# Key stacks with interleaved partition rows, one wide query projection, and head folding in 32-row products behind a weighted sum

**Profile.** One profiled execution on the slowest core, in us unless ns is written; L12 is line 12 of the kernel. 1 busy time (PEld: TensorE's weight loads), 2 busy tenths in 40 slices (PEclk: granted clock), 3 DMA queues, 4 the chain that ended last, 5 costly groups with the idle time before them and its releaser, 6 DMA issues.

```text
span 406.2 us, 8794 instructions; the slowest of 8 cores (398.0 to 406.2 us)
## 1 busy us (share of the span) xinstructions
PE 372.5 (92%) x3352; PEld 321.0 (79%) x3352; DVE 265.3 (65%) x694; ACT 225.9 (56%) x558; POOL 75.9 (19%) x128
## 2 busy tenths in 40 slices
PE   1998866999988999969999989999999999999997
PEld 0687645888667886758876877789889999999997
DVE  3637852657857578646678485656635959878971
ACT  1614754435867347744376647564644686567550
POOL 0342245022281213722024010000000000000000
PEclk9999988899999999989999999999999889899999
DMA  7979996290881906907439806420503776653000
GB/s 169 322 173 265 237 232 196 52 219 3 192 215 26 210 11 135 265 9 160 84 71 247 249 11 200 139 75 0 187 24 111 262 246 210 210 203 108 3 0 28
DMA packets 25818, 58.47 MB, mean 144 GB/s; under 512 B 4144, under 2 KB 16560, under 8 KB 25648
## 3 DMA queue, kind: packets, MB, share of 16 engines
q1 hardware_dynamic: 25072, 57.57, 51.9%
q10 hardware_dynamic: 704, 0.33, 0.3%
HBM read 37.95 MB, written 0.26 MB: 94 GB/s over the span
## 4 chain that ended last, share of the span: by engine, by line
PE 66%; DMA 13%; SPq 12%; issue 3%; DVE 3%; ACT 2%; POOL 0%; ACTq 0%; DVEq 0%
PE bank L361 14%; PE bank L1440 10%; PE bank L1401 10%; DMA stack<-KT_low 10%; SPq L264 8%; PE bank L413 7%; PE bank L898 4%; PE bank L433 4%; PE bank L963 4%; SPq L254 3%; PE bank L399 2%; DMA raw_wv<-in_wv 2%; PE bank L1423 2%; PE bank L1383 2%; PE bank L925 2%
## 5 line engine op out<-in xcount | busy, mean ns | idle before, releaser
L657 DVE CUSTOM_DVE_ANT_0 probs<-bank,bias 128x400 f32<-128x400 f32 (+2 forms) x128 | 70.9, 570 | 35.5 <-PE bank L399 35.0
L413 PE MATMUL bank<-ident,probs 128*128 128x128 f32 (+1 forms) x416 | 68.1, 286 | 9.9 <-ACT probs L567 9.9
L567 ACT ACTIVATE probs<-probs,neg_max 128x802 f32<-128x802 f32 x64 | 61.6, 964 | 22.7 <-DVE neg_max L662 22.7
L413 PEld LDWEIGHTS bank<-ident,probs 128*128 128x128 f32 (+1 forms) x416 | 48.0, 143 | 24.6 <-ACT probs L567 12.1
L399 PE MATMUL bank<-stack,QS 96*128 96x400 f32 (+1 forms) x128 | 46.0, 394 | 5.2 <-DVE top L657 4.4
L535 ACT COPY PT<-bank 128x512 f32<-128x512 f32 x64 | 33.7, 527 | 26.5 <-PE bank L413 25.8
L433 PE MATMUL bank<-PT,V 128*32 128x128 f32 (+1 forms) x832 | 37.6, 283 | 4.1 <-ACT PT L535 3.8
L535 DVE COPY PT<-bank 128x512 f32<-128x512 f32 x48 | 32.9, 686 | 7.5 <-PE bank L413 7.1
L553 ACT ACTIVATE KT_high<-bank,bk 128x400 fp32r<-128x400 f32 (+1 forms) x32 | 18.8, 595 | 32.6 <-PE bank L361 21.1
L323 POOL TENSOR_TENSOR QS<-queries,pairmask 96x128 fp32r<-96x128 f32 x32 | 14.2, 463 | 120.3 <-PE bank L399 119.6
L1481 ACT ACTIVATE h_raw<-bank,b 128x256 f32<-128x256 f32 x56 | 24.3, 503 | 22.1 <-PE bank L1401 16.2
(11 more groups left out here) (147 smaller groups left out, 871.1 us busy)
## 6 DMA issues: line engine op xcount, KB each, us to landing
raw_w<-in_w SPq DMA_DIRECT2D x16, 1024.0 KB, 6.6
stack<-KT_high SPq DMA_DIRECT2D x64, 200.2 KB, 4.2
stack<-KT_low SPq DMA_DIRECT2D x32, 200.2 KB, 4.3
bias<-in_bias SPq DMA_DIRECT2D x8, 800.5 KB, 12.3
raw_c<-in_ctxT SPq DMA_DIRECT2D x8, 401.0 KB, 5.6
raw_c<-in_ctxT SPq DMA_DIRECT2D x8, 400.0 KB, 8.6
a_wo<-in_a_wo SPq DMA_DIRECT2D x1, 2048.0 KB, 8.9
a_wq<-in_a_wq SPq DMA_DIRECT2D x1, 1536.0 KB, 9.5
```

What stands on the lines that cost most here:

```text
L413: last = nc.tensor.transpose(turn_bank[r][0:n, (t % 2) * D + i * P:(t % 2) * D + (i + 1) * P], probs[a % 2][:, i, t * P:t * P + n], ident[ ...
L567: nc.scalar.activation(probs[r][:, i, at:to], probs[r][:, i, at:to], ACT.Exp, bias=neg_max[r][:, i:i + 1], accum_out=total[r][:, i, half:h ...
L657: nc.vector.tensor_tensor_reduce(probs[r][:, i, at:at + n], score_bank[m % 2][:, 0:n], bias[:, 2 * a + i, at:at + n], 1.0, LOWEST, ALU.add ...
```

**Starting point.**

| what | before |
|---|---|
| median of 3 executions | 406.19 us (405.64 to 408.46) |
| profiled execution: its time, its span | 407.98 us, 406.2 us |
| spans of the 8 cores | 398.0 to 406.2 us |
| TensorE matmul busy | 372.5 us, 92% |
| VectorE, ScalarE busy | 265.3 us, 225.9 us |
| chain that ended last: TensorE, DMA, SyncE's queue | 66%, 13%, 12% |
| of it the copies into `stack` (DMA, then issuing at L264) | 10%, 8% |

**Reference program.**

```python
# x: (32, 64, 256), context: (32, 1601, 256), bias: (1, 16, 64, 1601); 16 heads of 16
def cross_attention(inputs_q, inputs_kv, bias, wq, bq, wk, bk, wv, bv, wo, bo):
    q = jnp.einsum('bld,dhk->blhk', inputs_q, wq) + bq
    k = jnp.einsum('bld,dhk->blhk', inputs_kv, wk) + bk
    v = jnp.einsum('bld,dhk->blhk', inputs_kv, wv) + bv
    q = q / jnp.sqrt(HEAD_DIM)
    attn = softmax(jnp.einsum('bqhd,bkhd->bhqk', q, k) + bias, axis=-1)
    ctx = jnp.einsum('bhqk,bkhd->bqhd', attn, v)
    return jnp.einsum('bqhd,hdf->bqf', ctx, wo) + bo

x = x + cross_attention(layernorm(x), context, ...)
x = x + gated_attention(layernorm(x), ...)
x = x + experts(layernorm(x), ...)
```

**Patch.**

- The columns of `wk` and the entries of `bk` are laid out so that row 4r+j of a block of `KT` is row r of pair j. The rows of one pair lie four apart, and its three copies go to rows 4r, 4r+1 and 4r+2 of `stack`. Rows 4r+3 are zeroed once at the start, one half of `stack` by VectorE and one by GpSimd.
- The queries take the same rows. ScalarE spreads `wq` four times into `wq_wide`, and a pair of heads is projected for all 128 rows with 2 matmuls instead of 6. The score matmul and GpSimd's operations on the queries take 128 rows; `pairmask` says which part a row holds.
- `fold_heads` takes eight matmuls with 32 rows of output instead of four with 64, and stands directly behind `weigh`, instead of in `beside`.

```diff
         def stack_keys(u, i):
...
-            rows = slice((2 * (a % 2) + i) * PR, (2 * (a % 2) + i + 1) * PR)
             for n, part in enumerate((KT[0], KT[0], KT[1])):
-                sp.dma_start(stack[n * PR:(n + 1) * PR, u % 2, i, :].bitcast(F32),
-                             part[rows, :].bitcast(F32)).then_inc(stacked[u % 2][i], 16)
+                sp.dma_start(stack[n::QH, u % 2, i, :].bitcast(F32),
+                             part[2 * (a % 2) + i::QH, :].bitcast(F32)).then_inc(stacked[u % 2][i], 16)
...
         def project_queries(p):
             for k in range(KC):
-                for n in range(STACK_PARTS):
-                    last = nc.tensor.matmul(queries_to(p)[n * PR:(n + 1) * PR, :], wq[:, k, p * PR:(p + 1) * PR], xnT[:, k, :],
-                                            start=(k == 0), stop=(k == KC - 1))
+                last = nc.tensor.matmul(queries_to(p), wq_wide[:, k, p * P:(p + 1) * P], xnT[:, k, :],
+                                        start=(k == 0), stop=(k == KC - 1))
...
-            nc.tensor.matmul(score_bank[m % 2][:, 0:n], QS[u % 2][0:SR, i, :, :], stack[0:SR, u % 2, i, at:at + n],
+            nc.tensor.matmul(score_bank[m % 2][:, 0:n], QS[u % 2][:, i, :, :], stack[:, u % 2, i, at:at + n],
...
         def fold_heads(b, a):
             pe.wait_ge(out_read, unit(b, a) + 1)
-            for h in range(QH):
-                last = nc.tensor.matmul(out_bank[a % 2][(h % 2) * LQ:(h % 2 + 1) * LQ, D + (h // 2) * HD:D + (h // 2 + 1) * HD],
-                                        raw_out[a % 2][:, h % 2, :], fold[:, h, :], start=True, stop=True)
+            for i in range(2):
+                for g in range(P // PR):
+                    h, half = 2 * i + g * PR // LQ, slice(g * PR % LQ, g * PR % LQ + PR)
+                    last = nc.tensor.matmul(out_bank[a % 2][g * PR:(g + 1) * PR, D + i * HD:D + (i + 1) * HD],
+                                            raw_out[a % 2][:, h % 2, half], fold[:, h, :], start=True, stop=True)
...
         def beside(b, a, f):
             u = unit(b, a)
-            if f == FOLD_AT and u:
-                fold_heads((u - 1) // NQ, (u - 1) % NQ)
...
             weigh(*first)
             weigh(*second)
+            for b, a, f in (first, second):
+                if f == FOLD_AT and unit(b, a):
+                    fold_heads((unit(b, a) - 1) // NQ, (unit(b, a) - 1) % NQ)
             turn_ahead(*second)
             beside(*second)
...
         act.dma_start(wq[:, :, :], dram["wq"].rearrange("(k p) n -> p k n", p=P)).then_inc(wq_loaded, 16)
...
+        act.wait_ge(wq_loaded, 16)
+        for k in range(KC):
+            nc.scalar.copy(wq_wide[:, k, :].rearrange("d (m n) -> d m n", n=QH),
+                           wq[:, k, :].rearrange("d (m n) -> d m n", n=1).to_broadcast([P, D, QH])).then_inc(wq_spread, 1)
...
+        nc.gpsimd.memset(stack[:, 1, :, :].bitcast(F32), 0.0).then_inc(stack_zeroed, 1)
...
+        nc.vector.memset(stack[:, 0, :, :].bitcast(F32), 0.0).then_inc(stack_zeroed, 1)
         dve.wait_ge(x_loaded, 16)
...
     c = np.ascontiguousarray
+    by_row = lambda v: v.reshape(*v.shape[:-1], KC, QH, PR).swapaxes(-1, -2)
-        "wk": a["L0_xattn_wk"].reshape(D, D),
+        "wk": by_row(a["L0_xattn_wk"].reshape(D, D)).reshape(D, D),
```

More of the change, by code:

```diff
@@ L30 @@
 PR = 2 * HD
-SR = 3 * PR
 NU = B * NQ
@@ L163, in cross_attention @@
     V = [sb(late, f"V{r}", [P, ST, D]) for r in range(2)]
+    probs_at = late.at
     probs = [sb(late, f"probs{r}", [P, 2, S]) for r in range(2)]
@@ L170, in cross_attention @@
     by_query = sb(late, "by_query", [P, NPAIR, HD])
-    fold, pairmask = sb(late, "fold", [P, QH, HD]), sb(late, "pairmask", [P, 2, LQ])
+    fold, pairmask = sb(late, "fold", [P, QH, HD]), sb(late, "pairmask", [P, 2, 2, LQ])
     bk, bv, bq = sb(late, "bk", [P, KC]), sb(late, "bv", [P, 2]), sb(late, "bq", [P, NPAIR])
@@ L177, in cross_attention @@
     stats, mv, std = sb(late, "q_stats", [P, NT, 6]), sb(late, "q_mv", [P, NT, 2]), sb(late, "q_std", [P, NT])
-    wq = sb(keep.starting, "wq", [P, KC, D])
+    wq, wq_wide = sb(keep.starting, "wq", [P, KC, D]), sb(Region(probs_at, keep.late.end), "wq_wide", [P, KC, QH * D])
     xn, xnT = sb(keep.starting, "q_xn", [P, NT, D]), sb(keep.starting, "q_xnT", [P, KC, TOK])
@@ L191, in cross_attention @@
     p_filled, k_high, p_kept = sem("c_projected"), sem("k_high"), sem("c_projection_kept")
+    stack_zeroed, wq_spread = sem("stack_zeroed"), sem("wq_spread")
     stacked = [[sem(f"stacked{r}_{i}") for i in range(2)] for r in range(2)]
@@ L258, in stack_keys @@
             b, a = u // NQ, u % NQ
+            if u == 0:
+                sp.wait_ge(stack_zeroed, 2)
             sp.wait_ge(p_kept, projected(b, ("k", a // 2, NCOL - 1)))
@@ L310, in stack_queries @@
             r, u = a % 2, unit(b, a)
-            low = slice(PR, 2 * PR)
-            q = lambda rows, i: queries[rows, 2 * a + i:2 * a + i + 1, b * LQ:(b + 1) * LQ].to_broadcast([rows.stop - rows.start, 2, LQ])
+            q = lambda i: queries[:, 2 * a + i:2 * a + i + 1, b * LQ:(b + 1) * LQ].to_broadcast([P, 2, LQ])
             if u >= 2:
@@ L322, in stack_queries @@
             for i in range(2):
-                nc.gpsimd.tensor_tensor(QS[r][0:SR, i, :, :], q(slice(0, SR), i), pairmask[0:SR, :, :], ALU.mult).then_inc(qs_high, 1)
+                nc.gpsimd.tensor_tensor(QS[r][:, i, :, :], q(i), pairmask[:, 1, :, :], ALU.mult).then_inc(qs_high, 1)
             pool.wait_ge(qs_high, 2 * u + 2)
             for i in range(2):
-                nc.gpsimd.tensor_tensor(raw_q[low, i, :, :], q(low, i), pairmask[low, :, :], ALU.mult).then_inc(raw_ready, 1)
+                nc.gpsimd.tensor_tensor(raw_q[:, i, :, :], q(i), pairmask[:, 0, :, :], ALU.mult).then_inc(raw_ready, 1)
             pool.wait_ge(raw_ready, 2 * u + 2)
             for i in range(2):
-                nc.gpsimd.tensor_tensor(QS[r][low, i, :, :], raw_q[low, i, :, :], QS[r][low, i, :, :].bitcast(F32),
+                nc.gpsimd.tensor_tensor(QS[r][:, i, :, :], raw_q[:, i, :, :], QS[r][:, i, :, :].bitcast(F32),
                                         ALU.subtract).then_inc(qs_ready, 1)
@@ L333, in gpsimd @@
         pool.wait_ge(half_ready, 1)
+        nc.gpsimd.memset(stack[:, 1, :, :].bitcast(F32), 0.0).then_inc(stack_zeroed, 1)
+        pool.wait_ge(stack_zeroed, 1)
         layer_norm_root(pool, nc, std, keep.minus_half, chain, std_ready)
@@ L494, in tensor @@
         last.then_inc(xT_filled, 1)
-        pe.wait_ge(wq_loaded, 16)
+        pe.wait_ge(wq_spread, KC)
         pe.wait_ge(xT_kept, 1)
@@ L557, in keep_queries @@
             act.wait_ge(q_filled, 2 * (p // 2) + 2)
-            nc.scalar.activation(queries[0:SR, p, :], queries_to(p)[0:SR, :], ACT.Identity,
-                                 bias=bq[0:SR, p:p + 1], scale=float(HD) ** -0.5).then_inc(q_kept, 1)
+            nc.scalar.activation(queries[:, p, :], queries_to(p), ACT.Identity,
+                                 bias=bq[:, p:p + 1], scale=float(HD) ** -0.5).then_inc(q_kept, 1)
         def exponentials(b, a, i, half):
@@ L600, in scalar @@
         act.dma_start(bq[:, :], dram["bq"]).then_inc(q_loaded, 16)
-        act.dma_start(pairmask[:, :, :], dram["pairmask"]).then_inc(mask_loaded, 16)
+        act.dma_start(pairmask[:, :, :, :], dram["pairmask"]).then_inc(mask_loaded, 16)
+        act.wait_ge(wq_loaded, 16)
+        for k in range(KC):
+            nc.scalar.copy(wq_wide[:, k, :].rearrange("d (m n) -> d m n", n=QH),
+                           wq[:, k, :].rearrange("d (m n) -> d m n", n=1).to_broadcast([P, D, QH])).then_inc(wq_spread, 1)
         act.wait_ge(xT_filled, 1)
@@ L1658, in laid_out @@
     repeated = lambda v: np.broadcast_to(v.reshape(1, -1), (P, v.size))
-    rows = np.arange(P) % PR // HD
+    rows, part = np.arange(P) // QH // HD, np.arange(P) % QH
+    by_row = lambda v: v.reshape(*v.shape[:-1], KC, QH, PR).swapaxes(-1, -2)
     query = np.arange(P) % LQ
@@ L1666, in laid_out @@
         "wq": a["L0_xattn_wq"].reshape(D, D),
-        "wk": a["L0_xattn_wk"].reshape(D, D),
+        "wk": by_row(a["L0_xattn_wk"].reshape(D, D)).reshape(D, D),
         "wv": a["L0_xattn_wv"].reshape(D, D),
-        "bq": np.tile(a["L0_xattn_bq"].reshape(NPAIR, PR).T, (P // PR, 1)),
-        "bk": a["L0_xattn_bk"].reshape(KC, P).T,
+        "bq": np.repeat(a["L0_xattn_bq"].reshape(NPAIR, PR).T, QH, axis=0),
+        "bk": by_row(a["L0_xattn_bk"].reshape(D)).reshape(KC, P).T,
         "bv": a["L0_xattn_bv"].reshape(NPAIR, 2, HD).transpose(0, 2, 1).reshape(P, 2),
@@ L1688, in laid_out @@
         "ident": np.eye(P, dtype=f),
-        "pairmask": np.repeat((rows[:, None] == np.arange(2)[None, :]).astype(f), LQ, axis=1).reshape(P, 2, LQ),
+        "pairmask": np.repeat(np.stack([(rows[:, None] == np.arange(2)[None, :]) & (part < n)[:, None] & (part >= m)[:, None]
+                                        for m, n in ((0, 3), (1, 2))], axis=1).astype(f), LQ, axis=2).reshape(P, 2, 2, LQ),
```

**After the run.** Change in run time: -5.6%.

| | before | after |
|---|---|---|
| median, measured together | 407.32 us | 384.62 us (384.27 to 384.87) |
| ratio to before, 95% interval | | 0.9438 (0.9384 to 0.9493) |
| spans of the 8 cores in the profiled execution | 398.0 to 406.2 us | 378.2 to 383.1 us |
| TensorE busy, idle (slowest core) | 372.5, 33.7 us | 359.2, 23.9 us |

A forecast was written before the change was run, and what follows sets the result against it. TensorE was taken as nearly always busy, except for waits on key-stack copies at the turns between batch elements. 406.2 - 5.0 (copies) - 0.8 (query projections) gave about 400.4 us, with 393 to 407 holding it 8 times in 10.

The forecast's parts named there:

- The gain forecast for the copies: Copies into the key stacks at the turns between batch elements: spreading their rows over all partitions saves 5.0 us.
- the other side: Copies held by queueing and memory traffic give nothing back, folding adds some 3 us: 409 us; slower by over 1%, 0.13.
- the 2.8 us of one alone: Landing time of a key-stack copy with the engines to itself; the three on the chain exceed it by 19.9 us.
- three stretches: Around turns between batch elements, TensorE idles 6.42, 3.24 and 4.30 us while waiting for copies into the key stacks.
- The third: Share of the 13.96 us at the turns expected back, 5 us, as copies still queue behind the context's load.
- The cap: TensorE's idle time around the turns between batch elements, 13.96 us together, limits what quicker copies can gain.
- The sum: Whole kernel: 406.2 less 5.0 for the copies and 0.8 for the query projections, about 400.4 us.
- The query projection: At the start, six products shrink to two: of 1.86 us on the chain perhaps 0.8 us goes.
- Folding: Folding products double but no longer switch the shape between others; set at zero.
- Zeroing the stacks and spreading the query weights: At the start, this work falls into the wait for the first loads and costs nothing counted.

**Why the prediction was wrong.**

The direction was right, and so was the place of the gain: 384.6 us after 407.3, where 400.4 had been predicted with 393 to 407 as the range. The gain forecast for the copies, 5.0 us, was a quarter of what they brought.

**The main cause is the place of the rows in the copies into the key stacks.** With the copies put back into blocks of 32 neighbouring rows, and all else as changed, the kernel took 405.8 us: 21.2 of the 22.7 us went. A copy then took 4.3 us to land (median), and 2.4 us with its rows four apart over all 128 partitions; the median of its packets of 6408 bytes took 505 ns, and 251 ns spread. With the rows two apart, over 64 partitions, a copy took 4.3 us again, a packet 504 ns and the kernel 403.5 us. So the other side, that queueing and not the place of the rows holds the copies, did not come. The Trainium skill, SBUF — State Buffer, section Door 1: The DMA port swizzle, says that a transfer's rate depends on how many of the 16 ports its partitions reach, that 32 neighbouring partitions and the 64 of one half both reach 8, and that all 128 reach 16; by its formula, an estimate, rows four apart reach all 16. The traces agree: 505, 504 and 251 ns a packet. That count of ports does not tell why a copy read four apart and written to a block took 8.4 us, twice as long as one with blocks at both ends.

**The step that failed is the sizing of the copies, at about 5 us.** It ran: the copies on the chain exceed the 2.8 us of one alone by 19.9 us, the idle time in three stretches caps the gain at 13.96 us, and a third of that comes back because the copies still queue behind the context's load. Four parts of it were wrong.

- What a copy needs alone. The 2.8 us were taken as a floor, and the gain was looked for only where copies compete. But the median packet of a copy became twice as quick, 251 ns after 505, and the quickest landing fell from 2.8 to 2.1 us. The median one, 2.4 us, lies below the supposed floor.
- The third. In stretches of the same lengths around the same copies TensorE was idle for 6.0 us afterwards, so 7.9 of the 13.96 us came back. The load in the way did stay as it was: all but the copies took 119.3 us on each DMA engine before and 118.6 us afterwards. The copies themselves fell from 91.6 to 48.5 us.
- The cap. Idle time was taken as all there was to win, though the prediction itself had read a clock of 0.77 in one stretch. Compared stage by stage with the kernel that has its copies in blocks, on the slowest core of each, the four stages of the cross-attention between the folds of the first and the last unit are 20.7 us shorter: 11.7 us less idle time, and 9.0 us less busy time for the same matmuls, at a granted clock of 1.00 instead of 0.94 to 0.97. With the waits went the lower clock, which had made the work behind them longer too.
- The stretches. Three turns of a batch element were counted. The last of the four stages, that with the last units, which no turn follows, gave 3.9 us of the 20.7 as well. The chain of waits before the change has a fourth long copy where it begins, and that of the changed kernel none:

```profile
221.69 6.96 DMA stack<-KT_low
```

That the copies on the chain were read as a price did not help. They still stand there with 8.14, 7.04 and 6.87 us after 12.74, 7.25 and 8.29. What they hold up is wider than the row says. ScalarE may not overwrite the projected keys before the copies have left them, and with blocks it stood 11.8 us in front of these writes, afterwards 4.2 us. The exponentials are behind them in its order, and TensorE's waits for exponentials in front of its turns were 9.3 us with blocks and 2.5 us afterwards.

The sum also started from the span, 406.2 us, which is 1.8 us less than the time of that execution, 407.98 us; against a miss of 15.8 us this matters little.

**The query projection was set at 0.8 us; at the full clock it gave 0.32 us, and on the slowest core nothing.** The rows are those of two pairs of heads and of the matmul behind them, on core 7, before and after. The trace shows each matmul as two passes.

```profile
21.55 1.93 PE L387 MATMUL bank<-q_xnT,wq 128*32 128x256 f32 x24
23.41 0.39 PE L361 MATMUL bank<-wv_high,cT_high 128*128 128x256 f32 x1
```

```profile
22.05 1.89 PE L389 MATMUL bank<-q_xnT,wq_wide 128*128 128x256 f32 x8
23.59 0.47 PE L364 MATMUL bank<-wv_high,cT_high 128*128 128x256 f32 x1
```

From start to start, 12 matmuls with 32 rows took 1.86 us and 4 with 128 rows 1.54 us, both at a clock of 1.00. The slowest core of the changed kernel did the latter at a clock of 0.81, in 1.87 us. A pass took 0.38 us in both, median: the narrow ones had run side by side, so a third of the matmuls was not a third of the time.

**Folding was set at zero, and the other side feared 3 us more from it.** It was a gain instead: with the old folding in its old place the kernel took 386.1 us, 1.5 us more, and from the third unit to the last fold, where every core has its full clock in both cases, it took 188.1 instead of 185.2 us on the mean of the cores, 3.0 us more for fifteen folds. On TensorE a fold became 0.42 us shorter, 0.33 of it from standing behind a product of its own shape and 0.09 from the narrower products. The Trainium skill, TensorEngine Tiling (Array Packing), section Key Properties, says that a change of tiling mode drains TensorE; the trace fits this in that products of 32 rows cost 0.43 us between others of 128 rows and 0.10 us behind others of 32, though no row shows the drain itself. Sixteen folds at 0.42 us would make 6.7 us. The 1.5 us understate the fold, since the slowest core of the changed kernel had a mean clock of 0.985 to 0.993 over its executions and that with the old folding 0.996 to 1.000, and the stretch at fault lies ahead of the first fold. Why only about half of the sum arrives even at the full clock is not shown.

**Zeroing the stacks and spreading the query weights was rightly counted as free.** The two zeroings take 2.73 and 2.77 us, beside the first load, which takes 4.57 us on the chain; the weights are spread in 2.0 us while TensorE waits for the normed queries.

**What to carry to other kernels.**

Where many small copies within SBUF run among large loads, look at the partitions that each of them touches, at both ends: here a copy of the same bytes in the same packets took 4.3 us over a block of 32 or one half of 64 partitions and 2.4 us spread over 128, while the loads beside them kept their time on the DMA engines. Change both ends: with one end alone in blocks the kernel took 397.0 and 439.9 us. A wait is worth more than its idle time where the granted clock is lower behind it, so add to the cap what the following stretch would gain at the full clock. Put small products behind others of the same shape, but do not expect the whole sum of the single savings. Before two times a few us apart are compared, look at the granted clock of each core, stretch by stretch.

**What the runs showed of the hardware.**

- A packet of 6408 bytes from SBUF to SBUF took 251 ns (median) with the rows four apart over 128 partitions at both ends, 505 ns between blocks of 32 partitions and 504 ns with rows two apart in one half of 64.
- A copy with its rows four apart at the read end and in a block at the written end took 8.4 us, twice as long as one with blocks at both ends (4.3 us); the other mixture took 4.4 us. The kernel took 439.9 and 397.0 us with them. No run here tells why the two mixtures differ.
- Twelve products of 32 rows on the same data took little longer than four of 128 rows: 1.86 us for 24 passes and 1.54 us for 8, both at a clock of 1.00.
